# First half's layers one place ahead, block norm's scale folded into the weights, second F2 by features

### What does this kernel compute?

```python
def ffn(x):                                   # hidden width 512
    h = silu(tlin(x, w1_w, w1_s)) * tlin(x, w2_w, w2_s)
    h = gelu(tlin(h, h1_w, h1_s), approximate=False)
    h = gelu(tlin(h, h2_w, h2_s), approximate=False)
    return tlin(h, w3_w, w3_s)                # tlin(x, w, s) = (x @ w.T) * s
def attn(x):                                  # 16 heads of 64; phi(x) = elu(x) + 1
    h = layernorm(x, ln1_g, ln1_b)
    Q, K, V = phi(h @ Wq), phi(h @ Wk), h @ Wv
    S, z = cumsum(K outer V), cumsum(K)       # over the tokens
    den = maximum(Q . z, 1e-6)
    x = x + ((Q . S) / den) @ Wo
    h = layernorm(x, ln2_g, ln2_b)
    return x + gelu(h @ Wf1, approximate=False) @ Wf2
x = x + 0.5 * ffn(layernorm(x))
x = x + attn(layernorm(x))
x = x + 0.5 * ffn(layernorm(x))
```

### What does the change do?

TensorE: F1 of L is issued ahead of the third chunk's output transposes, `proj` of L ahead of the third state step, the transposes back of F2 L inside the fourth chunk's outputs; F2 of R is computed by features (12 products of 256 columns and two transposes back) instead of by tokens; W3 of L is issued ahead of H1 of R; all of H2 L stands ahead of the first layer of R; of 10, 12 and 7 unread transposes 8, 8 and none are left. A layer's first two tiles alternate over their four inputs, and W3 of R begins each input with the high part. The block norm's scale is multiplied into Wf1 as it is split, and its shift becomes four one-column products whose result is the bias of F1's Gelu. The division's maximum becomes a minimum on the reciprocal inside the multiplication. Several low parts change engine, and the lists of ScalarE, VectorE and GpSimd are put in the new order, with ScalarE's `gated_high` copies between Gelus; `place` follows the order of TensorE.

```diff
     NORMS = ("A", "B", "aA", "aB", "fL", "fR", "tL", "tR")
-    AFFINE = {"aA": 0, "aB": 0, "fL": 2, "fR": 2}
...
         def low_by(j):
-            return "low_dve" if (j[1] in "LR" or j[:2] == ("H2", "A")) and j[2] % 2 else "low_pool"
+            by_dve = j[:2] == ("F1", "R") or j[2] % 2 and j[:2] in (("H2", "A"), ("H1", "L"), ("H2", "L"), ("H1", "R"), ("H2", "R"))
+            by_dve = by_dve or j == ("v", "R", KT - 1)
+            return "low_dve" if by_dve else "low_pool"
         def gated_hi_by(j):
...
                 ahead = [m for m in ms if m < 2] if len(ms) > 1 else []
-                order = [(m, k) for m in ahead for k in range(KT - 1)] + [(m, KT - 1) for m in ahead]
+                order = [(m, k) for k in range(KT) for m in ahead]
                 order += [(m, k) for m in ms if m not in ahead for k in range(KT)]
...
+            def last_by_tokens(U, terms):
+                hi, lo = ah[U][dst("H2")], al[U][dst("H2")]
+                job = ("W3", U)
                 b = use(job, HALF)
...
                 for k in range(KT):
                     cols = slice(W3 + k * P, W3 + (k + 1) * P)
-                    parts += [(hi[:, k, :], wh[:, cols], (low_by(("H2", U, k)), ("H2", U, k))), (lo[:, k, :], wh[:, cols], None)]
-                    if terms == 3:
-                        parts.append((hi[:, k, :], wl[:, cols], None))
...
+                    for j, (x, w) in enumerate(((hi, wh), (lo, wh), (hi, wl))[:terms]):
+                        if j == 0:
+                            pe.wait_ge(*done("gelu_hi", ("H2", U, k)))
+                        if j == 1:
+                            pe.wait_ge(*done(low_by(("H2", U, k)), ("H2", U, k)))
+                        for q in range(2):
+                            ins = nc.tensor.matmul(b[:, q * P:(q + 1) * P], x[:, k, q * P:(q + 1) * P], w[:, cols], start=(k == 0 and j == 0 and q == 0),
+                                                   stop=(k == KT - 1 and j == terms - 1), skip_group_check=True)
+                ins.then_inc(*finished(job))
...
+            def block_shifts():
+                b = use("shift")
+                pe.wait_ge(in_f, 16)
+                pe.wait_ge(in_v, 16)
+                for m in range(KT):
+                    ins = nc.tensor.matmul(b[:, m:m + 1], f_raw[:, m * P:(m + 1) * P], affine[:, 3:4], start=True, stop=True)
+                ins.then_inc(*step("pe_shift", "shift"))
...
-                for k in (KT - 2, KT - 1):
+                for k in range(KT):
                     pe.wait_ge(*done(low_by(("F1", U, k)), ("F1", U, k)))
-                cols = [slice(FH + k * P, FH + (k + 1) * P) for k in range(KT)]
-                three(b, [(fh[:, c], fl[:, c], hi[:, k, :], lo[:, k, :]) for k, c in enumerate(cols)]).then_inc(*finished(("F2", U)))
+                    cols = slice(FH + k * P, FH + (k + 1) * P)
+                    for j, (w, x) in enumerate(((fh, hi), (fh, lo), (fl, hi))):
+                        ins = nc.tensor.matmul(b, w[:, cols], x[:, k, :], start=(k == 0 and j == 0), stop=(k == KT - 1 and j == 2))
+                ins.then_inc(*finished(("F2", U)))
...
+                    if b == 1:
+                        between()
...
+                block_shifts()
                 keys_values("p0")
...
                     scores(n)
+                    if n == 2:
+                        projection(0)
                     state_step(n, 0)
                     if n == 0:
                         keys_t(1)
                     if n == 1:
                         keys_values(n + 1)
                     if n == 2:
-                        projection(0)
-                        keys_values(n + 1, "K")
                         rows(0)
-                        keys_values(n + 1, "V")
+                        keys_values(n + 1)
                     if not last_chunk:
                         state_step(n, 1)
+                    if n == 2:
+                        norm("fL")
                     if last_chunk:
                         block_last("L")
-                    outputs(n)
-                    if last_chunk:
-                        back("F2", "L")
-                    if n == 2:
-                        norm("fL")
+                        outputs(n, lambda: back("F2", "L"))
+                    else:
+                        outputs(n)
                     if n in (1, 2):
                         keys_t(n + 1)
-                    outputs_t(n)
                     if n == 2:
                         block_first("L")
-                unread(10, ("proj", 1))
+                    outputs_t(n)
+                unread(8, ("proj", 1))
                 projection(1)
                 norm("tL")
                 rows(1)
...
                 first("L", terms)
                 unread(6, ("T", "fR"))
                 norm("fR")
-                unread(12, ("F1", "R", 0))
+                unread(8, ("F1", "R", 0))
                 block_first("R")
-                hidden_layer("H1", "L", terms, (0,))
-                hidden_layer("H1", "L", terms, (1, 2))
-                block_last_by_tokens("R")
+                hidden_layer("H1", "L", terms, (0, 1))
+                hidden_layer("H1", "L", terms, (2,))
+                block_last("R")
                 hidden_layer("H1", "L", terms, (3,))
-                unread(7, ("H2", "L", 0))
-                hidden_layer("H2", "L", terms, (0,))
+                back("F2", "R")
+                hidden_layer("H2", "L", terms, (0, 1))
+                hidden_layer("H2", "L", terms, (2,))
                 norm("tR")
-                hidden_layer("H2", "L", terms, (1,))
+                hidden_layer("H2", "L", terms, (3,))
                 first("R", terms)
-                hidden_layer("H2", "L", terms, (2, 3))
+                last("L", terms)
                 hidden_layer("H1", "R", terms, (0, 1))
-                last("L", terms)
+                back("W3", "L")
                 hidden_layer("H1", "R", terms, (2,))
-                back("W3", "L")
                 hidden_layer("H1", "R", terms, (3,))
                 hidden_layer("H2", "R", terms)
                 last_by_tokens("R", terms)
...
-                    scale = {} if col is None else dict(scale=sc[:, col + m:col + m + 1])
+                    scale = dict(bias=block_shift[:, m:m + 1]) if col is None else dict(scale=sc[:, col + m:col + m + 1])
...
-                nc.scalar.copy(fh[:, :], f_raw[:, :]).then_inc(*step("f_hi", "f"))
+                act.wait_ge(in_v, 16)
+                nc.scalar.activation(fh[:, 0:FH], f_raw[:, 0:FH], ACT.Identity, scale=affine[:, 2:3])
+                nc.scalar.copy(fh[:, FH:2 * FH], f_raw[:, FH:2 * FH]).then_inc(*step("f_hi", "f"))
...
             for n in range(NCH):
                 last_chunk = n + 1 == NCH
+                if n == 2:
+                    proj_rows(0)
                 state_out(n, 1)
...
-                if n == 2:
-                    proj_rows(0)
                 if n in (1, 2):
                     keys_values(n + 1)
-                    state_out(n + 1, 0)
                 if n == 2:
                     table(ACT.Gelu)
+                    norm_high("fL")
                 if n in (1, 2):
+                    state_out(n + 1, 0)
                     keys_f(n + 1)
                 if last_chunk:
                     rows("F2", "L")
+                if n == 2:
+                    gelu("F1", "L", (0, 1))
                 out_high(n)
                 if n == 2:
-                    gelu("F1", "L")
+                    gelu("F1", "L", (2, 3))
             proj_rows(1)
             norm_high("tL")
             first_by_tanh("L")
-            gelu("F1", "R")
-            gelu("H1", "L", (0,))
-            gelu("H1", "L", (1, 2))
+            norm_high("fR")
+            gated_high("L", 1)
+            gelu("F1", "R", (0,))
+            gated_high("L", 2)
+            gelu("F1", "R", (1,))
+            gated_high("L", 3)
+            gelu("F1", "R", (2, 3))
+            gelu("H1", "L", (0, 1, 2))
+            rows("F2", "R")
             gelu("H1", "L", (3,))
-            gelu("H2", "L", (0,))
+            gelu("H2", "L", (0, 1, 2))
             norm_high("tR")
-            gelu("H2", "L", (1,))
+            gelu("H2", "L", (3,))
             first_by_tanh("R")
-            gelu("H2", "L", (2, 3))
-            gelu("H1", "R", (0, 1))
+            for m in (1, 2, 3):
+                gated_high("R", m)
             rows("W3", "L")
-            gelu("H1", "R", (2, 3))
+            gelu("H1", "R")
             gelu("H2", "R")
...
+                dve.wait_ge(*done("f_hi", "f"))
+                nc.vector.scalar_tensor_tensor(fl[:, 0:FH], f_raw[:, 0:FH], affine[:, 2:3], fh[:, 0:FH].bitcast(F32), ALU.mult, ALU.subtract)
+                nc.vector.tensor_tensor(fl[:, FH:2 * FH], f_raw[:, FH:2 * FH], fh[:, FH:2 * FH].bitcast(F32), ALU.subtract)\
+                    .then_inc(*step("f_lo", "f"))
...
```

(116 more changed lines are left out.)

9 lines of the change are left out of this document (2 added, 7 removed).

### What did one profiled run look like?

How to read it: one execution, slowest core, us unless ns; L and a number is a source line. 1 busy time by engine, 2 the same in 40 slices (tenths; PEclk the granted TensorE clock), 3 DMA queues, 4 the chain that set the end, 5 groups by cost and what they waited for, 6 DMA issues and landing times.

```text
span 181.8 us, 4209 instructions; the slowest of 8 cores (180.1 to 181.8 us)
## 1 busy us (share of the span) xinstructions
PE 167.1 (92%) x1657; PEld 141.3 (78%) x1657; DVE 128.3 (71%) x276; ACT 117.9 (65%) x234; POOL 65.9 (36%) x65
## 2 busy tenths in 40 slices
PE   6789999999997989999997999999988998998992
PEld 6778678887775868787786888978976888977992
DVE  0899999999467789848778847659669396357222
ACT  3168778797957596859975395279532248467770
POOL 2436599998358205053100000021301045324330
PEclk9999999999999999999999999999999999999997
DMA  4899900000000000001554307105000000000001
GB/s 112 230 299 331 348 29 0 2 0 0 0 4 0 0 0 5 0 0 29 132 104 92 63 5 161 17 4 117 4 4 0 0 0 4 0 0 4 5 24 32
DMA packets 7203, 9.82 MB, mean 54 GB/s; under 512 B 912, under 2 KB 4624, under 8 KB 7184
## 3 DMA queue, kind: packets, MB, share of 16 engines
q1 hardware_dynamic: 7184, 9.55, 20.0%
HBM read 6.11 MB, written 0.26 MB: 35 GB/s over the span
## 4 chain that ended last, share of the span: by engine, by line
PE 64%; DVE 18%; ACT 6%; issue 5%; DMA 2%; POOL 1%; POOLq 0%; ACTq 0%
PE banks L646 21%; PE banks L599 13%; PE banks L613 8%; PE banks L736 5%; PE banks L592 5%; PE banks L779 4%; PE banks L816 3%; PE banks L797 3%; DVE ot L1341 2%; DMA x_tok<-in_x_prefix 2%; PE banks L664 2%; DVE gateLR L1261 1%; DVE alL L1238 1%; DVE nh L1188 1%; DVE rden L1339 1%
## 5 line engine op out<-in xcount | busy, mean ns | idle before, releaser
L1493 POOL TENSOR_TENSOR alB<-fullAB,ahB 128x512 fp32r<-128x512 f32 x12 | 18.4, 1548 | 6.2 <-ACT ahB L989 4.6
L1002 ACT ACTIVATE ee<-banks 128x512 f32<-128x512 f32 x24 | 14.6, 609 | 7.2 <-PE banks L599 5.1
L1493 POOL TENSOR_TENSOR alA<-fullAB,ahA 128x512 fp32r<-128x512 f32 x10 | 17.9, 1810 | 3.5 <-DVE ahA L1252 2.1
L988 ACT ACTIVATE fullAB<-banks,sc 128x512 f32<-128x512 f32 x16 | 11.0, 690 | 6.5 <-PE banks L646 6.5
L1029 ACT COPY vs<-banks 64x520 f32<-64x520 f32 x16 | 9.4, 589 | 8.1 <-PE banks L736 8.0
L599 PE MATMUL banks<-wah,nh 128*128 128x512 f32 x32 | 13.3, 414 | 1.2 <-DVE nl L1190 1.1
L736 PEld LDWEIGHTS banks<-vt,kt 64*64 64x64 f32 (+1 forms) x352 | 11.8, 135 | 2.7 <-issue 2.2
L1303 DVE SCALAR_TENSOR_TENSOR kt<-ee,rr 128x512 f32<-128x512 f32 x16 | 10.6, 687 | 4.7 <-ACT rr L1004 4.7
L736 PE MATMUL banks<-vt,kt 64*64 64x65 f32 (+1 forms) x352 | 13.3, 221 | 0.6 <-ACT vs L1029 0.3
L587 PE MATMUL banks<-ident 128*128 128x128 f32 x83 | 12.3, 308 | 1.6 <-POOL ident L1467 1.6
L1481 POOL TENSOR_TENSOR root_fL<-spread_fL,power 128x2 f32<-128x2 f32 x1 | 1.1, 1093 | 34.8 <-DVE spread_fL L1166 34.8
(11 more groups left out here) (214 smaller groups left out, 504.5 us busy)
## 6 DMA issues: line engine op xcount, KB each, us to landing
vs<-vt SPq DMA_DIRECT2D x16, 130.0 KB, 2.4
w_raw<-in_ternary SPq DMA_DIRECT2D x4, 512.0 KB, 8.7
a_raw<-in_attn SPq DMA_DIRECT2D x4, 512.0 KB, 13.1
w_raw<-in_ternary SPq DMA_DIRECT2D x3, 256.0 KB, 5.8
qo<-qf SPq DMA_DIRECT2D x3, 256.0 KB, 3.5
f_raw<-in_plain SPq DMA_DIRECT2D x1, 512.0 KB, 16.6
x_tok<-in_x_prefix SPq DMA_DIRECT2D x1, 256.0 KB, 4.2
x_tok<-in_x_own SPq DMA_DIRECT2D x1, 256.0 KB, 4.5
```

The lines of the kernel that those rows point to most:

```text
L988: nc.scalar.activation(kept_full(job), src, ACT.Gelu, **scale).then_inc(*step("gelu_full", job))
L1002: nc.scalar.activation(ee[k % NE][:, :], bank(job), ACT.Exp).then_inc(*step("exp", job))
L1493: nc.gpsimd.tensor_tensor(al[U][dst(kind)][:, m, :], kept_full(job), ah[U][dst(kind)][:, m, :].bitcast(F32), ALU.subtract).then_inc(*step( ...
```

### What were the times without the change?

| | |
|---|---|
| median of 3 runs | 182.77 us (182.76 to 182.97) |
| profiled execution's own time | 183.76 us |
| its span, slowest core | 181.8 us (cores 180.1 to 181.8) |
| PE busy | 167.1 us (92%) |
| DVE, ACT, POOL busy | 128.3, 117.9, 65.9 us |
| chain that ended last | PE 64%, DVE 18%, ACT 6%, issue 5% |
| granted TensorE clock of the stretches from 110 to 178 us | 1.00 |

### Faster or slower?

Faster: a run takes 2.6% less time than it did.

The changed kernel takes 178.06 us, median of 4 runs (177.97 to 178.52), against 182.87 us (182.76 to 183.00) for the kernel before on the same chip: ratio 0.9742, 95% interval 0.9723 to 0.976, that is 4.8 us less. Its profiled execution took 178.52 us with a span of 176.7 us on the slowest core.

A forecast was written before the change was run, and what follows sets the result against it. TensorE was taken to bound the stretch from the third attention chunk (about 112 us) to the end. Terms: 0.7 + 1.3 + 2.2 + 0.4 - 0.7 = 3.9 us, giving 178.9 us, range 176.9 to 181.3.

The forecast's parts named there:

- F2 of R by features is worth 0.7 us: Second half's F2 on TensorE: 2.63 us by tokens against 1.66 us by features, less about 0.25 us for two transposes back.
- The 13 transposes fewer are worth 1.3 us: 13 of 29 ballast transposes before projection, F1 R and H2 L go: 1.7 us if covered work is ready earlier, 1.3 counted.
- Waits of 0.8, 0.5 and 0.5 us and smaller ones, together 2.2 us, go through moved work: TensorE waits met by work moved between producer and consumer: F1 L's low parts a place ahead, W3 L before H1 R.
- Division and tail together 0.4 us: Fourth term, the tail: W3 R starts on the high parts and the division loses one operation, 0.4 us gained.
- The four shift products cost 0.7 us: Counted against the gain, in the busy middle: 0.7 us, estimated from four 0.13 us transposes and a wait.
- The way to the other side: Slower, chance 0.07: late low parts of v L, F1 L and gated high parts delay H1 L, F2 L, H1 R; 184.0 us.

### Why was the prediction right and where it was not?

L and R are the two halves of a core's own tokens at the end of the kernel; F1 and F2 are the block's layers, H1, H2 and W3 those of the last feed-forward. The fold is the block norm's scale multiplied into the weights of F1, its shift into the bias of F1's Gelu.

The main cause of the 4.8 us is that VectorE's steps right in front of TensorE became shorter: the division lost one of three operations, and the block norm lost its scale-and-shift to the fold and its copy to ScalarE. Undone alone in the changed kernel, the old division costs 1.26 us from the first chunk's scores to the last scaling and the norm on the tokens 1.59 us, together 2.85 us, where the whole change took 4.94 us off this stretch (times 179.60 and 179.33 us). The moved work comes next: with W3 of L back behind the first half of H1 R the stretch is 1.22 us longer, with F2 of R by tokens 0.63 us, with the old order in the third and fourth chunk 0.53 us. With the 13 unread transposes put back it is 0.24 us longer. These six make 5.47 us, half a microsecond more than the whole, so the single prices hold for the changed kernel and not for the kernel before. There the new division alone took 1.98 us off the stretch.

Point by point:

- *The total, 3.9 us to 178.9 us, range 176.9 to 181.3.* Measured 178.06 us, 4.8 us less than before and inside the range. The terms do not make the sum in the way that the prediction said: the transposes were worth less, the division more, the shift products cost nothing, and the fold had no term. That the total came so near is in good part luck.
- *F2 of R by features is worth 0.7 us.* It was 0.63 us in the trace; the timed runs could not resolve it. The size is right in part by luck: F2 R takes 1.41 us where the prediction had 1.66 us, so it got 1.22 us shorter, and about 0.44 us of that came back as a wait in H2 L for VectorE's low part, which is not there with F2 R by tokens.
- *The 13 transposes fewer are worth 1.3 us.* This step failed: putting them back cost 0.24 us. The 1.7 us that the prediction began with counts seven as 0.93 us, though the next product starts 0.69 us behind the first of them (158.01 and 158.70 us in the kernel before), so all 13 hold TensorE for about 1.3 us. And they stood where TensorE waited anyway, so taking ballast away is worth only what the work behind it is sooner ready. Ahead of F1 R that was the fold: with the transposes of before put back F1 R still starts 0.4 us sooner than before, counted from R's projection, and with the norm on the tokens and 8 transposes it starts 0.9 us later than before (10.24 against 9.34 us). The prediction mentioned the shorter norm only as the condition of this term, and gave it no price.
- *Waits of 0.8, 0.5 and 0.5 us and smaller ones, together 2.2 us, go through moved work.* The moves measured 0.53 us (chunk order) and 1.22 us (W3 L), 1.75 us; the size is nearly right, but of the three waits only the one in front of H1 R goes through moved work. The wait of 0.8 us, most of it in front of F1 L, was for VectorE, which makes the norm's parts behind the division: in the kernel before, with no work moved, the new division alone cut the wait in front of F1 L from 0.63 to 0.14 us. The wait in front of F2 L, 0.5 us before, stayed away with the old order and the fold, and also with the new order and no fold; with neither of them it was still there, at 0.53 us. And W3 L covers 1.0 us (a wait of 1.25 us without it, 0.24 us with it), more than the 0.5 us wait of before: in the new order the last tiles of H2 L, which used to fill that place, are done earlier, so W3 L is all that is left to stand there.
- *Division and tail together 0.4 us.* This step failed by its size: the division alone was 1.26 us (undone in the changed kernel) to 1.98 us (alone in the kernel before), the stretch from W3 R to the last scaling gave 0.15 us. The prediction looked at TensorE's waits from 108 us on, and there the waits for the division's result come to 0.4 us. The division is called in every chunk; over the whole attention those waits are 1.2 us, 0.8 of them in the first chunk, and the wait in front of F1 L hangs on it too.
- *The four shift products cost 0.7 us.* They took 0.95 us of TensorE and cost nothing: at their place TensorE waited 1.09 us for the low part of the prefix's norm before, and waits 0.30 us behind them now.
- *The way to the other side: low parts on GpSimd and high parts between Gelus come late, three new waits eat everything.* In H1 L TensorE waits 0.3 us for GpSimd's low part, but it waited 0.46 us for VectorE's before. New are 0.5 us for a low part on VectorE in H2 L and 0.6 us more for R's norm (0.8 for 0.2 us), and they took part of the gain: from F2 R to H1 R the changed kernel is 0.22 us longer, with F2 R 1.2 us shorter and seven unread transposes fewer, but with W3 L (eight products of 0.12 us) in that stretch. They did not eat the gain.

In the new order the fold is worth more than its two operations because of where GpSimd works. With the norm on the tokens, VectorE's copy took 0.78 us and its low part 0.83 us while GpSimd subtracted and added beside them, against 0.29 and 0.43 us in the kernel before, where GpSimd's step ended as they began. The Trainium skill, "SBUF — State Buffer", section "Who interferes with whom", says that a VectorE instruction with two inputs in SBUF contends with a GpSimd instruction that reads SBUF, and that a cast can enter a mode that does so too. The trace agrees, with those four durations. With the fold the low part takes one input from PSUM, as the gate's first step does, and that step takes 0.41 us in the changed kernel with GpSimd at work beside it or not.

What stays open: the fold alone in the kernel before was not run, so its share there is argued from differences (0.94 us in the third chunk, as what is left with the old division and the old chunk order put back, and 0.4 us ahead of F1 R, as what is left with the unread transposes put back). The 1.59 us of the norm on the tokens are a price in the new order, 0.9 us of them VectorE beside GpSimd, which the kernel before did not pay. The new order within a layer's first two tiles, the low parts that changed engine and W3 R's early start were not tried alone.

### What carries over to other kernels?

Price a shortened helper at every place that calls it, and read the waits over all of them: here the window in which most of the diff acted hid two thirds of the division's wait. Then look at what the same engine does behind it, as a wait for that is also the helper's. Ballast that stands in front of a wait has next to no price by itself (here 0.24 us for about 1.3 us of TensorE); look at what ends the wait. Where one engine's step falls together with another's depends on the order, so the same step can take 2.7 times as long in the next order (0.78 us for 0.29).

### What did the runs show of the hardware?

- VectorE's 128x256 copy (f32 to `fp32r`) and subtraction, both from SBUF to SBUF, took 0.78 and 0.83 us beside a running GpSimd, 0.29 and 0.43 us without.
- Four f32 products with one moving column each run as eight matmuls and took 0.95 us.
- One wait can cost twice: with W3 L back behind the first half of H1 R TensorE stood still for 1.25 us ahead of H1 R on every core. Behind that wait the granted clock went from 1.00 to 0.50 (1.2 GHz) on two of the eight cores, while six cores kept 1.00. The two lost 1.3 to 1.4 us more than the six.
